# Where the next batch's layer norm, transposes and splits run in a two-layer attention kernel

### What is the reference?

```python
def block(x, ctx):                       # x (4, 512, 256), ctx (4, 1024, 192), 16 heads of 64
    y = layernorm(x)
    q, k, v = y @ w_q, ctx @ w_k, ctx @ w_v
    attn = softmax(einsum('bhid,bhjd->bhij', q, k) * 64 ** -0.5)
    return x + einsum('bhij,bhjd->bhid', attn, v) @ w_o + b_o
```

### What was edited?

VectorE's statistics, variance, scales and bias go to the segment's start, ahead of the output's normalisation. The groups move from segments 2 and 3 to 3 and 4 and the bias from 4 to 5; a group is normalised one segment ahead of its transposes. The transposes move from behind the first score of the second half into the exponentials' part, after the fourth score product; their high part is made after the sixth exponential, their low part after the output's. The low part of the next keys is made one head at a time, after the second and after the third maximum. In the prologue the first scores go ahead of the value products, some low parts move from GpSimd to VectorE, the keys of pair 1 use the spare bank, and the square root's table is loaded first. Cut to its core:

```diff
-                    STATS, ROOT, SCALES, GROUPS, BIAS = 0, 1, 2, (2, 3), 4
+                    STATS, ROOT, SCALES, GROUPS, BIAS = 0, 1, 2, (3, 4), 5
...
 (GpSimd, prologue)
-                        low_weights(0)
                         if source is not None:
-                            pool.wait_ge(sem["wlo"], 1)
                             pool.wait_ge(sem["chi0"], 2)
-                            nc.gpsimd.tensor_tensor(ctx_hl[DH:P, 0, :], bottom[DH:P, :], ctx_hl[DH:P, 0, :], ALU.subtract)\
-                                .then_inc(sem["clo0"], 1)
-                            pool.wait_ge(sem["clo0"], 2)
-                        low_weights(1)
+                            nc.gpsimd.tensor_tensor(ctx_lo[:, 0, half_of(1)], ctx_stage[:, half_of(1)], ctx_hi[:, 0, half_of(1)], ALU.subtract)\
+                                .then_inc(sem["clo1"], 1)
...
 (ScalarE, segment)
                             for p in range(8):
                                 exps(i, p)
+                                if p == 5 and next_group(i) is not None:
+                                    high_rows(next_group(i), PLACE["XT"])
...
-                            b, g = next_batch(i, ROOT), next_group(i)
+                            b, g = next_batch(i, ROOT), next_group(i + 1)
...
-                                high_rows(g, PLACE["XT"])
...
 (ScalarE, prologue)
+                            act.wait_ge(sem["id"], 2)
+                            nc.scalar.activation(junk[:, :], ones[:, 0:1], ACT.Sqrt)
                             high_weights(0)
+                            root(0)
                             high_context(0)
-                            root(0)
                             high_context(1)
...
 (VectorE, segment)
                             if i + 1 < SEGMENTS:
                                 low_keys(i + 1, 1)
-                            if i > 0:
-                                normalise(i - 1)
-                            if i + 1 < SEGMENTS:
-                                high_queries(i + 1)
-                            if i > 0:
-                                high_output(i - 1)
-                            if i + 1 < SEGMENTS:
-                                low_queries(i + 1)
-                            if i > 0:
-                                low_output(i - 1)
                             b = next_batch(i, STATS)
...
                             if b is not None:
                                 add_bias(b)
                             if i > 0:
+                                normalise(i - 1)
+                            if i + 1 < SEGMENTS:
+                                high_queries(i + 1)
+                            if i > 0:
+                                high_output(i - 1)
+                            if i + 1 < SEGMENTS:
+                                low_queries(i + 1)
+                            if i > 0:
+                                low_output(i - 1)
+                                if next_group(i) is not None:
+                                    low_rows(next_group(i), PLACE["XT"])
+                            if i > 0:
                                 add_output(i - 1)
                             if i + 1 < SEGMENTS:
                                 for qt in range(QT):
                                     maximum(i + 1, qt)
-                                    if qt == 1 and next_group(i) is not None:
-                                        low_rows(next_group(i), PLACE["XT"])
-                                    if qt == 2 and i + 2 < SEGMENTS:
-                                        low_keys(i + 2, 0)
+                                    if qt in (1, 2) and i + 2 < SEGMENTS:
+                                        low_keys(i + 2, 0, (qt - 1,))
...
 (VectorE, prologue)
-                        for g in range(2):
-                            low_rows(g, g)
+                        if source is not None:
+                            low_context(0)
+                            low_context(1)
+                        else:
+                            first_low_weights(0)
+                        low_rows(0, 0)
+                        first_low_weights(1)
+                        low_rows(1, 1)
                         low_keys(0, 0)
                         high_queries(0)
-                        low_keys(0, 1)
-                        low_queries(0)
                         dve.wait_ge(sem["pad"], 1)
                         maximum(0, 0)
+                        low_keys(0, 1)
                         maximum(0, 1)
-                        low_keys(1, 0)
+                        low_queries(0)
                         maximum(0, 2)
                         maximum(0, 3)
+                        low_keys(1, 0)
...
 (TensorE)
                         def total(i):
                             pe.wait_ge(sem["acc"], ACCS * (i + 1))
-                            if next_group(i) is not None:
-                                pe.wait_ge(sem["xlo"], next_group(i) + 1)
...
                         def output(i, half):
                             n = i + 3
                             if half == 0:
+                                if next_group(i + 1) is not None:
+                                    pe.wait_ge(sem["xlo"], next_group(i + 1) + 1)
...
 (TensorE, segment, after qk(i, p))
+                                g = next_group(i)
+                                if p == 3 and g is not None:
+                                    pe.wait_ge(sem["xn"], 2 * g)
+                                    pe.wait_ge(sem["inv"], i)
+                                    transpose_rows(g, xn, PLACE["XT"])
...
-                                g = next_group(i)
-                                if qt == 0 and g is not None:
-                                    pe.wait_ge(sem["xn"], 2 * g)
-                                    pe.wait_ge(sem["added"], BEFORE + 2 * (i - 1) + 1)
-                                    transpose_rows(g, xn, PLACE["XT"])
...
 (TensorE, prologue)
                         queries(0)
+                        score(0, 0)
                         project_values(0, 0)
                         project_values(0, 1)
-                        score(0, 0)
+                        score(0, 1)
                         project_values(0, 2)
                         project_values(0, 3)
-                        score(0, 1)
+                        score(0, 2)
                         keys(1, 0)
                         keys(1, 1)
-                        score(0, 2)
                         score(0, 3)
```

More of the change, by code:

```diff
@@ L210, in _ @@
                                 .then_inc(sem["lo"], 1)
-        attention_sems = sems(stack, "a", "raw rawv bias biased whi wlo whiv wlov one kproj qproj vproj hi qhi klo qlo dup0 dup1 vc score max "
+        attention_sems = sems(stack, "a", "raw rawv bias biased whi wlo whiv wlov one kproj qproj vproj hi first_hi qhi klo qlo dup0 dup1 vc score max "
                                           "mt mrow mdma qk exp acc total inv pv norm ohi olo out added staged chi clo "
@@ L243, in attention_phase @@
                 xn = sb(s, tag + "xn", [P, 2, DIM])
-                sem = attention_sems | sems(s, tag, "x0 x1 id top bot chi0 clo0" if source is not None else "")
+                sem = attention_sems | sems(s, tag, "x0 x1 id top bot chi0 clo0 clo1" if source is not None else "")
                 flat = probs[:, :, :, :].rearrange("p h n q -> p (h n q)")
@@ L262, in attention_phase @@
                     LAST = slice((QT - 1) * P, SEQ)
-                    FIRST_K0 = 7
+                    SPARE = 7
                     WEIGHTS = SEGMENTS + 3
@@ L278, in bank_of_keys, with bank_of_values @@
                     def bank_of_keys(i, half):
-                        return bank(FIRST_K0 if i == 0 and half == 0 else PLACE[f"K{half}"])
+                        return bank(SPARE if i < 2 and half == 0 else PLACE[f"K{half}"])
+                    def bank_of_values(pair, n):
+                        return bank(PLACE["VB"] if n % 2 else SPARE if pair == 0 else PLACE["VA"])
                     def raw_weights(n):
                         return raw_of.get(n, raw[:, :])
-                    STATS, ROOT, SCALES, GROUPS, BIAS = 0, 1, 2, (2, 3), 4
+                    STATS, ROOT, SCALES, GROUPS, BIAS = 0, 1, 2, (3, 4), 5
                     def next_batch(i, step):
@@ L346, in segment @@
                                     sp.wait_ge(sem["clo0"], 1)
+                                    sp.wait_ge(sem["clo1"], 1)
                                 sp.dma_start(ctx_stage[:, :], (ctx_top, ctx_bot)[n % 2][:, nb * SKV:(nb + 1) * SKV])\
@@ L427, in _ @@
                             pool.sem_clear(used)
-                        low_weights(0)
                         if source is not None:
-                            pool.wait_ge(sem["wlo"], 1)
                             pool.wait_ge(sem["chi0"], 2)
```

(64 more changed lines are left out.)

### What did one profiled run look like?

The page is one execution under the profiler, slowest core; times in us unless marked ns, Lnnn a source line. Parts: engine busy times, 40 slices in busy tenths (PEclk is TensorE's granted clock), DMA queues, the critical chain, the costliest instruction groups (busy, mean ns, idle before and its releaser), DMA issues. The chain is left out here.

```text
span 2744.7 us, 37538 instructions
## 1 busy us (share of the span) xinstructions
PE 2548.0 (93%) x13094; PEld 1781.3 (65%) x13094; DVE 2218.8 (81%) x2587; ACT 1237.7 (45%) x1751; POOL 1532.8 (56%) x1129
## 2 busy tenths in 40 slices
PE   7899999999999599999999889999998999987795
PEld 4566556556656378888888656565655666645684
DVE  6888888888888577777777778898988888866695
ACT  4454545445445233333333355454444544533384
POOL 5687877768787311111111177786786878770345
PEclk8999999999999799999999999999999999997997
DMA  4212112221211100000000121221221121205112
GB/s 127 52 43 64 50 47 49 59 52 43 72 47 45 48 33 23 23 23 27 25 23 17 43 74 43 53 58 39 60 55 52 43 56 46 50 18 205 45 50 88
DMA packets 115459, 141.88 MB, mean 52 GB/s; under 512 B 63744, under 2 KB 76928, under 8 KB 114304
## 3 DMA queue, kind: packets, MB, share of 16 engines
q1 hardware_dynamic: 110480, 132.95, 17.7%
q0 software_dynamic: 1536, 4.20, 0.5%
q10 hardware_dynamic: 3312, 3.02, 0.3%
HBM read 79.36 MB, written 10.22 MB: 33 GB/s over the span
## 5 line engine op out<-in xcount | busy, mean ns | idle before, releaser
L408 POOL TENSOR_TENSOR L1a_psums<-L1a_psums,L1a_probs 128x512 f32<-128x512 f32 x384 | 501.1, 1344 | 0.0
L408 POOL TENSOR_TENSOR L0a_psums<-L0a_psums,L0a_probs 128x512 f32<-128x512 f32 x384 | 500.7, 1341 | 0.3 <-ACT L0a_probs L480 0.3
L593 DVE TENSOR_REDUCE L0a_row_max<-psum 128x2 f32<-128x2048 f32 x128 | 293.4, 2292 | 85.5 <-PE psum L822 84.6
L593 DVE TENSOR_REDUCE L1a_row_max<-psum 128x2 f32<-128x2048 f32 x128 | 293.4, 2292 | 85.4 <-PE psum L822 84.5
L1064 POOL TENSOR_TENSOR L0e_w_lo<-L0e_raw,L0e_w_hi 128x768 fp32r<-128x768 f32 x34 | 63.7, 1874 | 497.4 <-ACT L0e_w_hi L1078 497.4
L480 ACT ACTIVATE L0a_probs<-psum 128x1024 f32<-128x1024 f32 x256 | 251.8, 1027 | 105.1 <-PE psum L845 105.1
L480 ACT ACTIVATE L1a_probs<-psum 128x1024 f32<-128x1024 f32 x256 | 251.7, 1027 | 104.1 <-PE psum L845 104.1
L1118 DVE SCALAR_TENSOR_TENSOR xres<-psum,L0e_weights_of,xres 128x256 f32<-128x256 f32 x544 | 225.6, 477 | 22.7 <-PE psum L1291 21.8
L859 PE MATMUL psum<-L1a_probs,L1a_v 128*64 128x512 f32 x1024 | 242.2, 605 | 0.0
L859 PE MATMUL psum<-L0a_probs,L0a_v 128*64 128x512 f32 x1024 | 242.2, 605 | 0.0
L1277 PE MATMUL psum<-xnT_hi,L0e_w_hi 128*128 128x512 f32 x544 | 214.1, 394 | 5.1 <-DVE L0e_hid L1126 5.0
(11 more groups left out here) (371 smaller groups left out, 6143.4 us busy)
## 6 DMA issues: line engine op xcount, KB each, us to landing
L0a_k_hs<-L0a_k_st SPq DMA_DIRECT2D x64, 256.0 KB, 3.7
L1a_k_hs<-L1a_k_st SPq DMA_DIRECT2D x64, 256.0 KB, 3.7
L0e_raw<-in_experts SPq DMA_DIRECT2D x34, 384.0 KB, 3.0
L0a_raw<-in_attention SPq DMA_DIRECT2D x33, 384.0 KB, 3.3
L1a_raw<-in_attention SPq DMA_DIRECT2D x33, 384.0 KB, 3.2
L1weights<-in_sorted SPq DMA_DIRECT2D x2, 6144.0 KB, 18.9
L0a_q_hh<-L0a_q_hh SPq DMA_DIRECT2D x64, 128.0 KB, 2.3
L1a_q_hh<-L1a_q_hh SPq DMA_DIRECT2D x64, 128.0 KB, 2.3
```

The source lines that it names most:

```text
L408: nc.gpsimd.tensor_tensor(psums[:, h, :], a, probs[:, h, kv, :], ALU.add).then_inc(sem["acc"], 1)
L593: nc.vector.reduce_max(row_max[:, qt, 0:33:32], psum[:, 0:4 * BANK].rearrange("p (h k) -> p h k", h=2), axis=AX.X).then_inc(sem["max"], 1)
```

### How fast was the old version?

| what | value |
|---|---|
| time, median of 3 runs | 2746.62 us (2745.07 to 2746.82) |
| profiled execution: its own time, its span | 2746.37 us, 2744.7 us |
| busy: TensorE, VectorE, ScalarE, GpSimd | 93%, 81%, 45%, 56% of the span |
| granted TensorE clock, mean | 0.957 |
| TensorE waiting for row maxima at the scores, each layer | 24.1 us in 11 waits |
| first layer: segment 0 starts at | 40.66 us |
| second layer: segment 0 starts at | 1581.67 us |
| plain segment: low part of the output ready, output product starts | 10.8 us, 11.4 us after the segment's start |

### What was predicted before the run?

TensorE was taken to bound the attention. Net 9.6 us per batch, times six 58, plus prologues' 5 and 3, made 66 us, taken as 62: 2684 us, range 2660 to 2714.

### Did it help?

Change in run time: -2.5%.

The kernel takes 2677.05 us (median of four runs, 2671.30 to 2679.74) against 2745.85 before: the ratio is 0.9752, 95% interval 0.9730 to 0.9774. The profiled execution took 2676.81 us, its span is 2675.1.

What follows compares the result with a forecast made beforehand.

Steps and rivals of the forecast that it cites:

- The main cause: Attention, before each new batch: VectorE's small layer-norm operations are held until the GpSimd instruction beside them ends; variance 6.2 us.
- The excess to be won: Two longer segments before each new batch: 6.5 + 7.1 = 13.6 us excess, less 4 us of waits, net 9.6 us.
- The clock: Over the whole kernel: some waits may lower TensorE's clock, so 62 us was taken instead of 66.
- The six should take about 1 us: The variance's six small operations, at the segment's start where GpSimd is idle for 3.08 us: about 1 us.
- The waits, forecast as delay less slack: TensorE's output product: waits of 0.5 us for statistics, 0.1 variance, 1.5 scales, 0.9 bias.
- 0.6 us of slack, and every delay beyond it is a wait: Output's split, now behind the moved operations: only 0.6 us of slack before TensorE's output product.
- Splitting the keys' low half gives about 0.4 us more: VectorE's split of the keys' low half adds about 0.4 us to the slack before TensorE's output product.
- The transposes: At their new place they wait for nothing, the reciprocal being done; 0.5 us for each of two per batch.
- The prologues: Before each layer's attention: scores ahead of value products, square root's table loaded early; 5 us first layer, 3 second.
- its own sum of 66: Whole kernel: 58 us from the batches plus the prologues' 5 and 3 us make 66 us.
- the other side: Slower case: chain keeps 6.2 us at the new place, about 2 us more per batch, 2755 us; slower 0.06.

### Why was the prediction right, and which terms were not?

The main cause was the one forecast: VectorE's layer-norm operations for the next batch were long only because GpSimd was adding beside them, and at the segment's start GpSimd is idle. A segment is the attention's work for one pair of heads; the variance and the scales run in segments 9 and 10 of a layer, and likewise in 1 and 2, 17 and 18. The variance fell from 6.2 to 0.92 us, and segments 9 and 10 from 32.84 and 33.51 us to 27.04 and 28.25. With VectorE's order put back alone the kernel took 2732.60 us, with the order alone changed 2700.74, against 2745.85 before and 2677.05 after. With GpSimd's additions 16 columns wide instead of 512 in those segments (most of the row sums left out), and the operations at their old place, the variance took 0.99 us and segments 9 and 10 took 26.38 and 26.93. So it is the neighbour and not the place, and not the waits between small operations either.

What the prediction did not have is that the waits cost twice. It took the excess of the two segments for TensorE's waiting; only 4.13 and 3.67 us of it were idle time. In most of the rest TensorE was working, at a clock that had fallen to half during the waits: four score matmuls took 1.22 us instead of 0.73. The clock granted in the two segments was 0.90 before and is 1.00 now. Over the segments 1 to 5, 8 to 13 and 16 to 21 of both layers 59 us went: 29.5 of them idle time, and an estimated 26 the clock (29.5 of busy time, less the 0.1 us by which a plain segment's is shorter).

Point by point:

- **The excess to be won.** The prediction counted 13.6 us per new batch and took off 4; segments 8 to 13 together fell from 172.69 to 162.70 us, 10.0 us per batch, against a net 9.6 forecast. That this came out so close is in part luck: the same six segments are now 5.3 us over plain and not 4, but two of them had already been 0.9 us over plain before, which the prediction left out, and a plain segment itself became 0.13 us shorter.
- **The clock** was expected as a loss ("some waits may also lower TensorE's clock"), and 4 us were taken off for it. In the batches' segments it was a gain, as said. The new waits of 1.77 us did not lower it in the full change's trace. They can: it fell for part of one of the six scales segments with one more statistics instruction, of two with the keys' low half in one piece and of four out of five with such a wait when the order alone was changed, at 1.4 to 1.5 us each.
- **"The six should take about 1 us"** held (0.92). The scales took 2.26 us, one of their operations being held until GpSimd's weights were split, as foreseen.
- **The waits, forecast as delay less slack, were mis-sized.** Statistics, variance, scales and bias were to cost 0.5, 0.1, 1.5 and 0.9 us; they cost 0.55, 0.53, 1.77 and 0.55. Delays of 1.41 and 0.92 us (statistics and variance) gave the same wait, since the step "0.6 us of slack, and every delay beyond it is a wait" is wrong. The output's high and low parts are made between GpSimd's additions as well, so their end moves in steps of about 1.25 us, one addition: the low part is ready about 10.8 us after the segment's start in a plain segment, 12.0 with statistics, variance or bias, 13.3 with the scales, while TensorE comes at 11.4. One more instruction of 0.43 us ahead of them changed none of these waits.
- **"Splitting the keys' low half gives about 0.4 us more"** failed as slack: with the low half in one piece the waits were the same 0.55, 0.52 and 1.77. It paid elsewhere, which the prediction did not have: plain segments went from 26.37 to 26.24 us and went back to 26.36 with the low half in one piece. Before, the last maximum was ready only as TensorE came for it; now VectorE is 0.3 us ahead.
- **The transposes** wait for nothing at their new place, as forecast, and make their segments 26.67 us, 0.43 over plain (0.5 forecast). They are not the main cause: with VectorE's order put back and the transposes left at the new place, segments 9 and 10 were 31.97 and 33.27 us.
- **The prologues** were to give 5 and 3 us. Segment 0 of the first layer starts 6.1 us earlier (34.60 instead of 40.66), but lasts 31.37 us instead of 28.10 and gives 3.3 back, so 2.8 are left. Of the 3.3 us, 1.7 are idle time of TensorE (0.6 before, 2.3 now) and 1.6 busy time; the clock granted in the segment is 0.84, where it was 0.90. In it TensorE waits 1.1 us for the last row maxima that ScalarE copies, and ScalarE had waited 4.8 us for a weight transfer just before (5.7 in the kernel before). The second layer's prologue gave 5.6 us, from its first matmuls to segment 1. The sum, 8.4, is near the forecast 8 with both terms off, which is luck. No run put a prologue back alone, so which of its changes gave what is not shown.

Together: 59 us from the batches' segments, 3.5 from the others, 8.4 from the prologues, less 1.3 given back between and behind the two, are the 69.6 us of span. The prediction of 2684 us was 7 us high, mostly because it took 62 of its own sum of 66 and did not have the plain segments. Its time for the other side, 2755 us, does not follow from its "about 2 us more per batch": six times 2 us on 2746.6 is 2759, or 2751 with the prologues' 8 taken off.

The Trainium skill, "SBUF — State Buffer", section "Who interferes with whom", says that a VectorE instruction with two inputs in SBUF and a GpSimd instruction that reads SBUF exclude one another for the whole instruction, and so do a copy, cast or tensor_scalar in a two-port mode and a GpSimd instruction. The traces agree: five of the variance's six operations, the tensor_scalar among them, took 1.20 to 1.25 us beside additions and 0.16 to 0.17 without, and a product of the scales ended within 0.02 us of GpSimd's split of the weights (310.82 and 310.80).

### What carries over to other kernels?

Before moving a chain of small VectorE operations, compare the same instruction in two stretches: 1.20 us beside GpSimd's additions and 0.17 without them says that the chain's price is its neighbour's, and that a gap of GpSimd is the place for it, even ahead of work on the critical path. Look there too for operations that seem to have slack: if they wait for the neighbour's instructions, a small delay costs nothing or a whole step. And read a long segment's busy time beside its idle time: here a wait of about 4 us also left the matmuls behind it at half clock.

### What was not expected of the hardware?

Not every operation was held. The variance's first three do not depend on one another and are issued back to back; in the kernel before, the first (at 304.33) took 1.25 us, the second 0.15 and the third 1.25 again, and so in all six batches. The three behind them, each of which waits for the one before it, took 1.20 us each:

```profile
305.51 0.15 DVE L637 TENSOR_TENSOR L0a_var<-L0a_stats 128x4 f32<-128x4 f32 x1
305.59 1.25 DVE L638 TENSOR_TENSOR L0a_dif<-L0a_stats 128x4 f32<-128x4 f32 x1
306.87 1.20 DVE L639 SCALAR_TENSOR_TENSOR L0a_dif<-L0a_dif 128x4 f32<-128x4 f32 x1
```

The reciprocal of four columns, with one input, wasn't held at all: in the changed kernel it ran from 309.35 to 309.53, in the middle of GpSimd's split of the weights (308.97 to 310.80), while the product behind it took 1.26 us.

A held operation mostly goes at the end of the addition beside it, but not always: with VectorE's order alone changed, one cast of 128x512 stayed held through ten additions in a row, 12.49 us, where the other 63 such casts took at most 1.50.

And GpSimd pays as well: in the changed kernel the additions beside the output's high and low parts took 1.48 and 1.73 us instead of 1.29:

```profile
289.93 1.48 POOL L412 TENSOR_TENSOR L0a_psums<-L0a_psums,L0a_probs 128x512 f32<-128x512 f32 x1
291.37 1.28 POOL L412 TENSOR_TENSOR L0a_psums<-L0a_psums,L0a_probs 128x512 f32<-128x512 f32 x1
292.62 1.73 POOL L412 TENSOR_TENSOR L0a_psums<-L0a_psums,L0a_probs 128x512 f32<-128x512 f32 x1
```
